# Graph network on Trainium2: first-layer edge outputs laid out by feature and then edge tile

## Chip, cores and metric

One NeuronCore of a Trainium2 chip (trn2). Times are device microseconds of one execution of the whole program; the less, the better. Engines: PE = TensorE, DVE = VectorE, ACT = ScalarE, POOL = GpSimd, SP = SyncE, which here only issues DMAs.

## What is computed

Two graph layers over N = 3125 nodes with 32 features and E = 53125 edges, sorted by target node `dst`, all in fp32. Only the first layer matters here. For every edge it forms a tensor product of the features of its two nodes with weights that a small network makes out of the edge's 10 attributes, and sums the results by target:

```python
h = 2.0 ** 0.5 * relu(emb @ W1 / 10.0 ** 0.5)
w = (h @ W2 / 16.0 ** 0.5).reshape(E, 7, 16, 8)
s_out = PW_S * (einsum('eu,euw->ew', xs, wa_s) + INV_SQRT3 * einsum('eui,ei,euw->ew', xv, y1, wb_s))
g_out = PW_S * (...)                                   # the same with wa_g, wb_g
v_out = PW_V * (...)                                   # 8 vectors of 3 components
s_act = TANH_GAIN * tanh(s_out)
gates = TANH_GAIN * tanh(g_out)
edge_ftr = concatenate([s_act, (gates[:, :, None] * v_out).reshape(E, 24)], axis=1) * norm[:, None]
return segment_sum(edge_ftr, edge_dst, num_segments=N)
```

`s_out` and `g_out` are 8 numbers per edge, `v_out` is 8 x 3. Before and after each layer come layer norms and a residual; the second layer is an attention layer with 8 heads and a feed-forward part.

## The kernel before

The edges are padded to 128 x 416: partition p holds 416 edges in a row, and column j over all 128 partitions is "edge tile" j. Four tiles make a chunk (c, 104 of them), two chunks a pair (m, 52), four chunks a group of 16 tiles (g or i, 26). The first layer runs over the chunks; the order of the work is written out by hand on every engine, and the engines meet at semaphores alone.

POOL gathers the source rows, one indirect DMA per tile (L357, 416 times), into a ring of 8 chunks. ACT copies them into rows (`place_sources`, L838 and L840, chunk c + 3 in turn c) and does the same with the target rows (`place_targets`, L827 and L829). DVE adds for a pair the part along the edge's direction (`along_n`, L527, L529, L533). PE turns a chunk of rows (`turn`, L1067), ACT takes them out of PSUM (`take_turned`, L847) and the hidden layer's output too (`take_hidden`, L854). PE applies the weights in three units (`units`, L1087), DVE multiplies each with the hidden values (`product`, L548: 128 x 1024, three per chunk), PE sums over the hidden dimension (`sum_hidden`, L1097), which gives for a pair of chunks 32 feature rows x 512 in four quarters of the partitions. ACT takes these (`take_features`, L861), PE turns them back so that edges are on partitions (`turn_back`, L1108), and the result stands in one PSUM bank (`back`), 128 x 512: four blocks of 128 columns, one per tile t of a chunk, each with two halves (the two chunks of the pair) of two times 32 columns, of which 24 are used.

From there on come the lines that the change touches:

- `take_tiles(m)` (ACT, L863 to L874): two copies (one per chunk of the pair) of 128 x 192 from `back` into `tp_out`, 48 numbers per edge, for 16 tiles, in two buffers. It waits for `tiles_back` (PE) and, from g = 2, for `post_read` and `gates_out` two groups ago; it raises `tiles_out`. PE's `turn_back` waits for `tiles_out` of the pair before, and so does `along_sum`.
- `gates(g)` (ACT, L881): tanh of the first 16 numbers into `sg`.
- `along_sum(g)`, `vectors(g)` (DVE, L556 and L560): `vbuf` = the direction times numbers 16 to 23, plus numbers 24 to 47. 128 x 384 each.
- `scalar_messages(g)` (DVE, L568 and L569): `sg` times the edge's weight, the first 8 into `msg`, the other 8 into `sgn`.
- `vector_messages(g)` (DVE, L574): `vbuf` times `sgn` into features 8 to 31 of `msg`.
- `running_sums0(g)` (DVE, L579): a scan over `msg`, which is held by feature and then tile, with a first column for what is carried over: 32 x 17. The scan wants it in this order. `take_sums0` (ACT, L890, L891) brings the sums to edge order for the store to memory and carries the last column on.

DVE's order within a group i is `after_product` (L581): behind product (q, o) of chunk 4i + q come `along_n` at (0, 2) and (2, 2), `spread_starts` (a second scan, L539) at (1, 2), `along_sum` of group i - 1 at (1, 1), `vectors` at (2, 1), `scalar_messages` at (3, 1), `vector_messages` and `running_sums0` at (3, 2). ACT's order is the loop at L903: at odd q first `take_tiles`, at q = 1 `gates` behind it, then `place_sources`, `take_turned`, `take_hidden` for the next chunk and the rest. PE's order is the loop at L1114: two units, a sum at even chunks, `turn` of the next chunk, at odd chunks `turn_back`, the third unit, the hidden layer of the next chunk, a sum. What stands behind the last group (L605 to L609, L924 to L928) has no products to run beside.

The layouts before: `tp_out` is tile, number (48 dense floats per tile); `vbuf`, `sg` and `sgn` are tile, component, feature; `msg` is feature, tile. So the DVE lines that write `msg` write it across its order.

Of the kernel before, what the change touches and what calls it, by code (L numbers as in the profile page):

```python
# [22 lines left out]
ALU = mybir.AluOpType  # L23
ACT = mybir.ActivationFunctionType
# [3 lines left out]
P = 128  # L28
# [9 lines left out]
U = 8  # L38
TC = 4
CE = TC * P  # L40
NCH = J // TC
RING = 4
# [6 lines left out]
OUTS = 48  # L49
# [15 lines left out]
def tensor_network(nc, x, src, dst_ext, dst_ends, emb, vec, weight, w1rep, w_units, w_units_e, unit_kinds, sum_k, ident, tri,  # L65
# [13 lines left out]
    with ExitStack() as ctx:  # L79
# [10 lines left out]
        def views(area, sizes, start=0):  # L90
            got, at = [], start
            for s in sizes:
# [7 lines left out]
        msg = msg_.rearrange("p (c j) -> p c j", c=C)  # L100
# [8 lines left out]
        pr_, xt_, hid_, emb_, g_, v_, sg_, sgn_, fm_, wu_, wue_, kinds_, sumk_, w1_, vn_ = views(  # L109
            area_b, [4 * 2 * UNITS * CE, 2 * CE, 2 * CE, RING * CE, 2 * 16 * OUTS, 16 * 24, 16 * 16, 16 * 8, 2 * CE,  # L110
                     2 * P, 2 * P, 4, UNITS * C, P, 2 * TC * S3 // 2])
# [3 lines left out]
        mlp_rows = slice(V_AT + 32, V_AT + 32 + EMB)  # L115
        emb_ring = emb_[mlp_rows, :].rearrange("p (s e) -> p s e", s=RING)
        w1_s = w1_[mlp_rows, :]
        tp_out = g_.rearrange("p (s t c) -> p s t c", s=2, c=OUTS)
        vbuf = v_.rearrange("p (t k w) -> p t k w", t=16, k=3)
        sg = sg_.rearrange("p (t w) -> p t w", t=16)  # L120
        sgn = sgn_.rearrange("p (t w) -> p t w", t=16)
        by_feature = fm_.rearrange("p (s e) -> p s e", s=2)
        w_u, w_ue = (v.rearrange("p (r n) -> p r n", r=2) for v in (wu_, wue_))
        sumk_s = sumk_.rearrange("p (v n) -> p v n", v=UNITS)
# [14 lines left out]
        vec_, wt_, r_, dlo_, dhi_, dbf_ = views(area_e, [3 * J, J, J, J, J, J])  # L139
        nvec = vec_.rearrange("p (i j) -> p i j", i=3)  # L140
# [18 lines left out]
        m, pen17 = ([v.rearrange("p (h j) -> p h j", h=HEADS) for v in vs] for vs in (m_, pen_))  # L159
        dif = [v.rearrange("p (k h j) -> p k h j", k=2, h=HEADS) for v in (dif0_, dif1_)]  # L160
        w = [v.rearrange("p (h j) -> p h j", h=HEADS) for v in (w0_, w1_)]
# [44 lines left out]
        turned_x, hidden_p, back, features = tp[:, 0, :], tp[:, 1, :], hp, po  # L206
# [19 lines left out]
        post_read, gates_out, gates_read, scanned0, msg_carried = (  # L226
            sem("post_read"), sem("gates_out"), sem("gates_read"), sem("scanned0"), sem("msg_carried"))
# [165 lines left out]
        def _(dve):  # L393
            step = Steps(dve, dve_step)
# [65 lines left out]
            for k in range(2):  # L460
                ins = dve.tensor_copy(hist_rows[:, k, B64 * k:B64 * k + B64], po[0:2 * A, 0:B64])
# [16 lines left out]
            first = dst_s[:, 1:2]  # L478
# [15 lines left out]
            for k in (1, 2):  # L494
                step(dve.tensor_tensor(dlo_, nvec[:, k, :], nvec[:, k, :], ALU.mult))
                ins = dve.tensor_tensor(r_, r_, dlo_, ALU.add)
# [23 lines left out]
            n_of = lambda cols: nvec[:, :, cols].rearrange("p i t -> p t i").unsqueeze(3)  # L520
# [27 lines left out]
                dve.tensor_tensor(prod[:, c % 4, ORDER[o]], rep[:, n % 2], hid[:, c % 2, :].unsqueeze(1).to_broadcast([P, 2, CE]),  # L548
                                  ALU.mult).then_inc(prod_done, 1)

            out_of = lambda g, first, n: tp_out[:, g % 2, :, first:first + n]
            weight_of = lambda g: wt_[:, 16 * g:16 * g + 16].unsqueeze(2).to_broadcast([P, 16, 8])

            def along_sum(g):
                dve.wait_ge(tiles_out, 2 * g + 2)
                step(dve.tensor_tensor(vbuf, n_of(slice(16 * g, 16 * g + 16)).to_broadcast([P, 16, 3, 8]),  # L556
                                       out_of(g, 16, 8).unsqueeze(2).to_broadcast([P, 16, 3, 8]), ALU.mult))

            def vectors(g):
                dve.tensor_tensor(vbuf, vbuf, out_of(g, 24, 24).rearrange("p t (k w) -> p t k w", k=3), ALU.add).then_inc(post_read, 1)  # L560

            to = msg[:, :, 1:17].rearrange("p c t -> p t c")

            def scalar_messages(g):
                dve.wait_ge(gates_out, g + 1)
                if g > 0:
                    dve.wait_ge(msg_carried, g)
                dve.tensor_tensor(to[:, :, 0:8], sg[:, :, 0:8], weight_of(g), ALU.mult)  # L568
                dve.tensor_tensor(sgn, sg[:, :, 8:16], weight_of(g), ALU.mult).then_inc(gates_read, 1)  # L569

            def vector_messages(g):
                dve.wait_ge(gates_read, g + 1)
                dve.wait_ge(post_read, g + 1)
                step(dve.tensor_tensor(to[:, :, 8:32].rearrange("p t (w k) -> p t k w", k=3), vbuf,  # L574
                                       sgn.unsqueeze(2).to_broadcast([P, 16, 3, 8]), ALU.mult))

            def running_sums0(g):
                dve.wait_ge(masks_ready, g + 1)
# [55 lines left out]
            for k in range(2):  # L634
                step(dve.tensor_tensor(att_s[:, k, :], att_s[:, k, :], wgat_s[0:C, :], ALU.mult))
                ins = dve.reduce_sum(vatt[:, 8 * k:8 * k + 8], att_s[:, k, :].rearrange("p (h c) -> p h c", c=C), AX.X)
# [29 lines left out]
            for h in range(HEADS):  # L666
                ins = dve.tensor_tensor_scan(d8[:, :, h], same_prev[:], d8[:, :, h], carry_in[:, h:h + 1], ALU.mult, ALU.add)
# [113 lines left out]
        def _(act):  # L781
# [81 lines left out]
            def take_tiles(m):  # L863

                g = m // 2
                act.wait_ge(tiles_back, m + 1)
                if g >= 2:
                    act.wait_ge(post_read, g - 1)
                    act.wait_ge(gates_out, g - 1)
                for half in range(2):  # L870
                    to = tp_out[:, g % 2, TC * (2 * m % RING + half):TC * (2 * m % RING + half) + TC, :]
                    ins = act.activation(to.rearrange("p t (k n) -> p t k n", k=2),  # L872
                                         back[:].rearrange("p (t h k n) -> p t h k n", t=TC, h=2, k=2)[:, :, half, :, 0:3 * U], ACT.Copy)
                ins.then_inc(tiles_out, 1)  # L874

            def gates(g):
# [3 lines left out]
                    act.wait_ge(gates_read, g)  # L880
                act.activation(sg, out_of0(g), ACT.Tanh, scale=PW_S).then_inc(gates_out, 1)  # L881

            out_of0 = lambda g: tp_out[:, g % 2, :, 0:16]

            def take_sums0(g):

# [387 lines left out]
```

## Time and profile before

| | us |
|---|---|
| median of 3 runs | 1503.41 (1503.29 to 1505.26) |
| the profiled execution, its own time | 1501.04 |
| its span in the trace | 1498.9 |
| first layer's edge loop, in the trace | about 130 to 711 |

The profile is of one execution. The page gives the busy time of every engine; the timeline gives each instruction with its start and length, from the span's start, and in brackets how long the engine stood idle before it and what released it. Instructions of an engine overlap by some 0.1 us, so from one start to the next is what an instruction holds the engine for. "x2" are two alike in a row. The granted PE clock is at its full 2.4 GHz throughout the loop.

### The profile page before, as it was taken

What the parts mean: (1) busy time and instruction counts of PE and PEld (TensorE: products, weight loads), DVE (VectorE), ACT (ScalarE), POOL (GpSimd) and SP (SyncE); (2) the same over time, 40 slices, a digit from 0 to 9 for tenths busy, and PEclk for the clock granted to TensorE, in tenths of its full rate; (3) what the DMA queues carried; (4) which work ended last, traced back from release to release, by engine and by line L of the source; (5) the groups of instructions that cost most, each with busy time, mean ns of one, the idle gap of its engine ahead of it and who ended that gap; (6) DMA issues with size and microseconds to landing.
All of it is one profiled execution on the core that took longest, in us unless ns stands there. A gap on an engine that the chain in (4) does not pass through costs nothing.

```text
span 1498.9 us, 13832 instructions
## 1 busy us (share of the span) xinstructions
PE 665.1 (44%) x4227; PEld 307.8 (21%) x4227; DVE 1091.5 (73%) x1195; ACT 722.4 (48%) x1165; POOL 959.4 (64%) x944
## 2 busy tenths in 40 slices
PE   3905899999999999997030000000000000000375
PEld 3901333333333333332030000000000000000273
DVE  7633899999999999998030478877777787784442
ACT  0003555555555555553010167667677776666021
POOL 3077777777777777770617777777777777751600
PEclk9999999999999999999555555555555555555585
DMA  8001111111111111110011124333444433334300
GB/s 299 11 11 38 32 43 39 38 44 37 38 45 37 44 40 44 38 31 24 18 20 53 18 79 137 110 116 132 139 139 139 139 128 105 125 134 182 86 10 11
DMA packets 62813, 110.65 MB, mean 74 GB/s; under 512 B 34993, under 2 KB 50205, under 8 KB 59034
## 3 DMA queue, kind: packets, MB, share of 16 engines
q1 hardware_dynamic: 32362, 88.15, 16.2%
q0 software_dynamic: 30384, 21.69, 8.4%
q8 instruction: 31, 0.51, 0.1%
q14 instruction: 36, 0.29, 0.1%
HBM read 34.44 MB, written 75.45 MB: 73 GB/s over the span
## 4 chain that ended last, share of the span: by engine, by line
POOL 30%; PE 25%; issue 20%; DVE 17%; ACT 4%; DMA 2%; SPq 1%; POOLq 0%; DVEq 0%; ACTq 0%
POOL area_b L372 25%; PE banks L1087 9%; DVE area_b L548 6%; PE banks L1097 4%; PE banks L1050 3%; PE banks L1067 2%; DVE area_b L527 2%; DVE area_a L574 1%; POOL at_starts L350 1%; DVE area_b L704 1%; POOL agg L342 1%; POOL at_starts L366 1%; ACT area_a L985 1%; DVE area_b L529 1%; ACT area_a L827 1%
## 5 line engine op out<-in xcount | busy, mean ns | idle before, releaser
L357 POOL DMA_INDIRECT area_a<-node_table,src_s x416 | 439.6, 1057 | 126.8 <-issue 119.5
L372 POOL DMA_INDIRECT area_b<-src_table,src_s x416 | 398.1, 957 | 126.8 <-issue 126.8
L548 DVE TENSOR_TENSOR area_b<-banks,area_b 128x1024 f32<-128x1024 f32 x312 | 370.3, 1214 | 19.6 <-PE banks L1087 16.2
L1087 PE MATMUL banks<-area_b 32*128 32x512 f32 x1248 | 289.9, 652 | 18.7 <-DVE area_b L548 13.7
L1159 PE MATMUL banks<-ident_s,chain_area 128*8 128x128 f32 x1 | 0.4, 376 | 595.1 <-DVE chain_area L717 595.1
L704 DVE TENSOR_TENSOR_SCAN area_b<-banks,area_b 128x1122 f32<-128x1122 f32 x104 | 250.6, 2469 | 0.1
L985 ACT ACTIVATE area_a<-area_b 128x2112 f32<-128x2112 f32 x52 | 203.7, 3920 | 0.0
L1097 PE MATMUL banks<-area_b 128*32 128x512 f32 x1248 | 166.8, 608 | 0.0
L962 ACT ACTIVATE banks<-area_e 128x1056 f32<-128x1056 f32 x104 | 106.9, 1043 | 59.7 <-DVE area_b L704 59.6
L1087 PEld LDWEIGHTS banks<-area_b 32*128 32x128 f32 x1248 | 93.8, 186 | 151.5 <-DVE area_b L548 51.5
L693 DVE TENSOR_TENSOR area_b<-banks,area_e 128x4096 f32<-128x4096 f32 x26 | 115.0, 4423 | 13.6 <-ACT area_a L985 12.2
L1159 PEld LDWEIGHTS banks<-ident_s,chain_area 128*8 128x8 f32 x1 | 0.1, 83 | 595.2 <-DVE chain_area L717 595.2
L847 ACT ACTIVATE area_b<-banks 128x512 f32<-128x512 f32 x104 | 61.5, 591 | 118.3 <-PE banks L1067 118.3
L1075 PE MATMUL banks<-area_b 10*128 10x512 f32 x208 | 117.2, 643 | 0.0
L1067 PE MATMUL banks<-ident_s,area_a 128*128 128x128 f32 x416 | 69.6, 291 | 78.4 <-DVE area_a L533 75.4
L674 DVE TENSOR_TENSOR area_e<-area_b,area_a 128x128 f32<-128x128 f32 x26 | 10.4, 401 | 108.1 <-DMA area_b<-src_table,src_s 108.1
L941 ACT ACTIVATE area_e<-area_e 128x128 f32<-128x128 f32 x26 | 8.0, 309 | 161.1 <-DVE area_e L684 161.1
L854 ACT ACTIVATE area_b<-banks 128x512 f32<-128x512 f32 x104 | 61.8, 594 | 44.4 <-PE banks L1075 44.4
L1067 PEld LDWEIGHTS banks<-ident_s,area_a 128*128 128x128 f32 x416 | 44.5, 143 | 165.8 <-issue 94.5
L872 ACT ACTIVATE area_b<-banks 128x192 f32<-128x192 f32 x104 | 28.7, 328 | 91.1 <-PE banks L1108 91.1
L342 POOL DMA_INDIRECT agg<-sums,end_i x25 | 24.9, 998 | 45.9 <-DMA sums<-area_a 38.6
L350 POOL DMA_INDIRECT at_starts<-area_e,start_i x25 | 25.8, 1033 | 42.1 <-DVE end_i L473 34.8
(214 smaller groups left out, 1161.1 us busy)
## 6 DMA issues: line engine op xcount, KB each, us to landing
sums<-area_a SPq DMA_DIRECT2D x26, 2176.0 KB, 6.9
at_starts<-area_a SPq DMA_DIRECT2D x1, 6656.0 KB, 21.6
area_a<-node_table,src_s POOLq DMA_INDIRECT x416, 2.4
area_a<-at_starts SPq DMA_DIRECT2D x26, 256.0 KB, 2.8
sums<-area_a SPq DMA_DIRECT2D x26, 256.0 KB, 2.0
area_b<-src_table,src_s POOLq DMA_INDIRECT x416
area_b<-emb SPq DMA_DIRECT2D x104, 20.0 KB
at_starts<-area_a SPq DMA_DIRECT2D x1, 1664.0 KB, 25.4
```

What stands on the lines that cost most here:

```text
L357: pool.indirect_dma_start(xs_ring[:, c % AHEAD, j % TC, :], None, node_table0, bass.IndirectOffsetOnAxis(ap=src_s[:, j:j + 1], axis=0)).th ...
L372: pool.indirect_dma_start(rows1[:, g % SLOTS, j % 16, :], None, src_table1, bass.IndirectOffsetOnAxis(ap=src_s[:, j:j + 1], axis=0)).then_ ...
L548: dve.tensor_tensor(prod[:, c % 4, ORDER[o]], rep[:, n % 2], hid[:, c % 2, :].unsqueeze(1).to_broadcast([P, 2, CE]), ALU.mult).then_inc(pr ...
L693: dve.tensor_tensor(z[k][:, :, 0:C, 1:17], x_by_c[k].unsqueeze(1).to_broadcast([P, HEADS, C, 16]), w[k].unsqueeze(2).to_broadcast([P, HEAD ...
L704: dve.tensor_tensor_scan(of, f_[n % 2], of, 0.0, ALU.mult, ALU.add).then_inc(scanned1, 1)
L854: act.activation(hid[:, c % 2, :], hidden_p, ACT.Relu, scale=(2.0 / 10.0 / K) ** 0.5).then_inc(hidden_ready, 1)
L962: act.activation(f[n % 2][:, :, :, 1:17], dif[g % 2][:, 1, 2 * q:2 * q + 2].unsqueeze(2).to_broadcast([P, 2, C1, 16]), ACT.Exp).then_inc(d ...
L985: act.activation(sums1_by_edge[k][:, :, rows], z_[k].rearrange("p (n j) -> p j n", j=17)[:, 1:17, rows], ACT.Copy).then_inc(z_taken, 1)
L1067: ins = pe.transpose(turned_x[:, P * t:P * t + P], x_rows[:, c // RING % 2, TC * (c % RING) + t, :], ident_s[:])
L1075: pe.matmul(hidden_p, w1_s, emb_ring[:, c % RING, :], start=True, stop=True).then_inc(hidden_done, 1)
L1087: ins = pe.matmul(rep[:, n % 2, k, :], w_u[rows, slot, :], x_t[rows, c % 2, :], start=True, stop=True)
L1097: ins = pe.matmul(features[C * tile:C * tile + C, :], sumk_s[:, r, :], prod[:, (2 * m + tile // 2) % 4, r, tile % 2, :], start=o == 0, sto ...
```

## The change

`tp_out`, `vbuf`, `sg` and `sgn` keep their sizes and places, and are held by feature and then tile: 16 tiles are now the innermost dimension. `take_tiles` writes `tp_out` so: its innermost dimension goes over the four tiles of a chunk, one element in each 128-column block of the PSUM bank, and four dense floats in the output. `gates` reads the first 16 x 16 as one dense piece. `along_sum`, `vectors`, `scalar_messages` and `vector_messages` run with the 16 tiles innermost, in their inputs and in what they write to `msg`; the weight and the direction are read along the tiles and broadcast over the features. The order of the work, the waits and the number of instructions and elements are as before.

```diff
--- before.py
+++ after.py
@@ -115,10 +115,10 @@
         mlp_rows = slice(V_AT + 32, V_AT + 32 + EMB)
         emb_ring = emb_[mlp_rows, :].rearrange("p (s e) -> p s e", s=RING)
         w1_s = w1_[mlp_rows, :]
-        tp_out = g_.rearrange("p (s t c) -> p s t c", s=2, c=OUTS)
-        vbuf = v_.rearrange("p (t k w) -> p t k w", t=16, k=3)
-        sg = sg_.rearrange("p (t w) -> p t w", t=16)
-        sgn = sgn_.rearrange("p (t w) -> p t w", t=16)
+        tp_out = g_.rearrange("p (s c t) -> p s c t", s=2, c=OUTS)
+        vbuf = v_.rearrange("p (k w t) -> p k w t", t=16, k=3)
+        sg = sg_.rearrange("p (w t) -> p w t", t=16)
+        sgn = sgn_.rearrange("p (w t) -> p w t", t=16)
         by_feature = fm_.rearrange("p (s e) -> p s e", s=2)
         w_u, w_ue = (v.rearrange("p (r n) -> p r n", r=2) for v in (wu_, wue_))
         sumk_s = sumk_.rearrange("p (v n) -> p v n", v=UNITS)
@@ -548,31 +548,29 @@
                 dve.tensor_tensor(prod[:, c % 4, ORDER[o]], rep[:, n % 2], hid[:, c % 2, :].unsqueeze(1).to_broadcast([P, 2, CE]),
                                   ALU.mult).then_inc(prod_done, 1)
 
-            out_of = lambda g, first, n: tp_out[:, g % 2, :, first:first + n]
-            weight_of = lambda g: wt_[:, 16 * g:16 * g + 16].unsqueeze(2).to_broadcast([P, 16, 8])
+            out_of = lambda g, first, n: tp_out[:, g % 2, first:first + n, :]
+            weight_of = lambda g: wt_[:, 16 * g:16 * g + 16].unsqueeze(1).to_broadcast([P, 8, 16])
 
             def along_sum(g):
                 dve.wait_ge(tiles_out, 2 * g + 2)
-                step(dve.tensor_tensor(vbuf, n_of(slice(16 * g, 16 * g + 16)).to_broadcast([P, 16, 3, 8]),
-                                       out_of(g, 16, 8).unsqueeze(2).to_broadcast([P, 16, 3, 8]), ALU.mult))
+                step(dve.tensor_tensor(vbuf, nvec[:, :, 16 * g:16 * g + 16].unsqueeze(2).to_broadcast([P, 3, 8, 16]),
+                                       out_of(g, 16, 8).unsqueeze(1).to_broadcast([P, 3, 8, 16]), ALU.mult))
 
             def vectors(g):
-                dve.tensor_tensor(vbuf, vbuf, out_of(g, 24, 24).rearrange("p t (k w) -> p t k w", k=3), ALU.add).then_inc(post_read, 1)
-
-            to = msg[:, :, 1:17].rearrange("p c t -> p t c")
+                dve.tensor_tensor(vbuf, vbuf, out_of(g, 24, 24).rearrange("p (k w) t -> p k w t", k=3), ALU.add).then_inc(post_read, 1)
 
             def scalar_messages(g):
                 dve.wait_ge(gates_out, g + 1)
                 if g > 0:
                     dve.wait_ge(msg_carried, g)
-                dve.tensor_tensor(to[:, :, 0:8], sg[:, :, 0:8], weight_of(g), ALU.mult)
-                dve.tensor_tensor(sgn, sg[:, :, 8:16], weight_of(g), ALU.mult).then_inc(gates_read, 1)
+                dve.tensor_tensor(msg[:, 0:8, 1:17], sg[:, 0:8], weight_of(g), ALU.mult)
+                dve.tensor_tensor(sgn, sg[:, 8:16], weight_of(g), ALU.mult).then_inc(gates_read, 1)
 
             def vector_messages(g):
                 dve.wait_ge(gates_read, g + 1)
                 dve.wait_ge(post_read, g + 1)
-                step(dve.tensor_tensor(to[:, :, 8:32].rearrange("p t (w k) -> p t k w", k=3), vbuf,
-                                       sgn.unsqueeze(2).to_broadcast([P, 16, 3, 8]), ALU.mult))
+                step(dve.tensor_tensor(msg[:, 8:32, 1:17].rearrange("p (w k) t -> p k w t", k=3), vbuf,
+                                       sgn.unsqueeze(1).to_broadcast([P, 3, 8, 16]), ALU.mult))
 
             def running_sums0(g):
                 dve.wait_ge(masks_ready, g + 1)
@@ -868,9 +866,9 @@
                     act.wait_ge(post_read, g - 1)
                     act.wait_ge(gates_out, g - 1)
                 for half in range(2):
-                    to = tp_out[:, g % 2, TC * (2 * m % RING + half):TC * (2 * m % RING + half) + TC, :]
-                    ins = act.activation(to.rearrange("p t (k n) -> p t k n", k=2),
-                                         back[:].rearrange("p (t h k n) -> p t h k n", t=TC, h=2, k=2)[:, :, half, :, 0:3 * U], ACT.Copy)
+                    to = tp_out[:, g % 2, :, TC * (2 * m % RING + half):TC * (2 * m % RING + half) + TC]
+                    ins = act.activation(to.rearrange("p (k n) t -> p k n t", k=2),
+                                         back[:].rearrange("p (t h k n) -> p h k n t", t=TC, h=2, k=2)[:, half, :, 0:3 * U], ACT.Copy)
                 ins.then_inc(tiles_out, 1)
 
             def gates(g):
@@ -880,7 +878,7 @@
                     act.wait_ge(gates_read, g)
                 act.activation(sg, out_of0(g), ACT.Tanh, scale=PW_S).then_inc(gates_out, 1)
 
-            out_of0 = lambda g: tp_out[:, g % 2, :, 0:16]
+            out_of0 = lambda g: tp_out[:, g % 2, 0:16, :]
 
             def take_sums0(g):
```

## Rows read from the trace of the kernel before

**Rows 1.** The page, part 1: busy time (share of the span) and instructions of an engine.

```profile
PE 665.1 (44%) x4227; PEld 307.8 (21%) x4227; DVE 1091.5 (73%) x1195; ACT 722.4 (48%) x1165; POOL 959.4 (64%) x944
```

**Rows 2.** Busy us (x instructions) by stretch: length, PE, PEld, DVE, ACT, POOL, clock, DMA.

```profile
166.90:694.00 527.10, 484.71 (x3072) 175.28 (x3072) 500.24 (x601) 293.47 (x717) 397.25 (x373) 1.00 0.17 39
```

**Rows 3.** Timeline of DVE, one group: start us, length us, line, shapes, [idle before <- releaser].

```profile
304.98 0.56 DVE L527 TENSOR_TENSOR area_b<-area_a,area_e 128x384 f32<-128x384 f32 x1 [0.81 <-ACT area_a L829]
...
308.51 0.36 DVE L568 TENSOR_TENSOR area_a<-area_b,area_e 128x128 f32<-128x128 f32 x1
308.72 0.27 DVE L569 TENSOR_TENSOR area_b<-area_b,area_e 128x128 f32<-128x128 f32 x1
308.91 1.21 DVE L548 TENSOR_TENSOR area_b<-banks,area_b 128x1024 f32<-128x1024 f32 x1
310.05 0.88 DVE L574 TENSOR_TENSOR area_a<-area_b 128x384 f32<-128x384 f32 x1
310.96 1.29 DVE L579 TENSOR_TENSOR_SCAN area_a<-area_a 128x544 f32<-128x544 f32 x1
312.17 3.65 DVE L548 TENSOR_TENSOR area_b<-banks,area_b 128x1024 f32<-128x1024 f32 x3
...
319.25 0.55 DVE L556 TENSOR_TENSOR area_b<-area_e,area_b 128x384 f32<-128x384 f32 x1
```

**Rows 4.** Timeline of PE, the same group.

```profile
306.38 0.66 PE L1067 MATMUL banks<-ident_s,area_a 128*128 128x128 f32 x4 [1.03 <-DVE area_a L533]
...
313.42 0.70 PE L1087 MATMUL banks<-area_b 32*128 32x512 f32 x2 [0.53 <-DVE area_b L548]
...
320.39 1.42 PE L1087 MATMUL banks<-area_b 32*128 32x512 f32 x6
...
321.12 0.19 PEld L1087 LDWEIGHTS banks<-area_b 32*128 32x128 f32 x2 [0.43 <-DVE area_b L548]
```

**Rows 5.** Groups of instructions of DVE, by shape: count, busy us, mean ns, idle before.

```profile
L574 DVE TENSOR_TENSOR area_a<-area_b 128x384 f32<-128x384 f32 x26 | 22.8, 878 | 0.0
...
L560 DVE TENSOR_TENSOR area_b<-area_b 128x384 f32<-128x384 f32 x26 | 14.2, 548 | 0.0
```

**Rows 6.** The same for ACT; last, the one execution of L642 (ns min/median/max).

```profile
L847 ACT ACTIVATE area_b<-banks 128x512 f32<-128x512 f32 x104 | 61.5, 591 | 118.3 <-PE banks L1067 118.3
...
L872 ACT ACTIVATE area_b<-banks 128x192 f32<-128x192 f32 x104 | 28.7, 328 | 91.1 <-PE banks L1108 91.1
L890 ACT ACTIVATE area_a<-area_a 128x512 f32<-128x512 f32 x26 | 28.4, 1091 | 2.9 <-DVE area_a L579 2.9
...
L642 DVE COPY area_e<-banks x1: 366/366/366, 772.7 to 772.7; 128x200 f32<-128x200 f32 x1
```

**Rows 7.** Timeline of ACT, around `take_tiles` at q = 1.

```profile
318.26 0.55 ACT L872 ACTIVATE area_b<-banks 128x192 f32<-128x192 f32 x2 [1.38 <-PE banks L1108]
...
319.49 0.57 ACT L847 ACTIVATE area_b<-banks 128x512 f32<-128x512 f32 x1
...
320.44 0.30 ACT L838 ACTIVATE area_a<-area_a 128x128 f32<-128x128 f32 x1
```

**Rows 8.** Timelines of ACT and DVE behind the last group.

```profile
707.34 0.55 ACT L872 ACTIVATE area_b<-banks 128x192 f32<-128x192 f32 x2 [0.75 <-PE banks L1108]
...
707.92 0.56 DVE L556 TENSOR_TENSOR area_b<-area_e,area_b 128x384 f32<-128x384 f32 x1 [1.10 <-ACT area_b L872]
```

**Rows 9.** Timeline of POOL, gathers of source rows; last, the page's DMA issues.

```profile
299.18 1.85 POOL L357 DMA_INDIRECT area_a<-node_table,src_s  x1 [0.30 <-ACT area_a L840]
...
314.56 0.94 POOL L357 DMA_INDIRECT area_a<-node_table,src_s  x1 [0.30 <-issue]
...
496.95 0.94 POOL L357 DMA_INDIRECT area_a<-node_table,src_s  x1 [0.30 <-ACT area_a L840]
...
517.88 0.95 POOL L357 DMA_INDIRECT area_a<-node_table,src_s  x1 [0.30 <-ACT area_a L840]
...
area_a<-node_table,src_s POOLq DMA_INDIRECT x416, 2.4
```


## The prediction

> **What bounds the kernel now.** I read the busy times first [rows 1]: VectorE (DVE) is the busiest engine, but only with 73%, so no share of the whole span says what a saving is worth. Next the busy time of the stretch in which the first layer's 16-tile group repeats without change, 24 times [rows 2]: 527.1 / 24 = 21.96 us a group, DVE busy for 500.2 / 24 = 20.84 of it, TensorE (PE) for 20.20, GpSimd (POOL) for 16.6, ScalarE (ACT) for 12.2. Two engines at 95% and 92%: the order of the work within a group must be read, not the shares.
>
> So I followed one group on DVE in order of time [rows 3]. DVE stands still once: 0.81 us ahead of L527, until ACT's L829 is done. From there, 304.98, it runs without a gap to L556 at 319.25 and the product behind it. PE in the same group [rows 4]: it waits 1.03 us for L533 (`along_ready`) ahead of the turn at 306.38, and 0.53 us for the product of 312.17 ahead of L1087 at 313.42. Its weight load for the next unit at 321.12 is again released by DVE's product. Read together: from 304.98 to 321.1, 16 us, DVE sets the pace. Then PE's matmuls, a turn, and ACT's `take_hidden` and `place_targets` do, until DVE's 0.81 us wait ends one group after it did the time before. Everything of DVE before 321 is on the path, and of DVE behind it (the scan L539, L560) up to 0.81 us is not.
>
> **The change part by part.** It moves four small tiles from (edge tile, feature) to (feature, edge tile) and alters no count: seven lines execute as often as before, with the same elements, waits and increments. No DMA is touched and no wait is added or moved. What changes is how each instruction steps through memory.
>
> L574, vector messages. Now its output is written with a step of 51 floats, since `msg` is already by feature. It takes 879 ns for 384 elements, while L560, the same 384 elements with a dense output, takes 548 [rows 5]. Afterwards the output runs along 16 tiles in 64-byte pieces, and both inputs are dense. I take L560's time: 331 ns saved. L574 is followed by L579, which waits for its end (310.05 + 0.88 = 310.93, next start 310.96), so all of it is on DVE's path [rows 3].
>
> L568, scalar messages. Step of 17 floats in the output, 0.36 us, against 0.27 for L569 with the same elements and a dense output [rows 3]. But starts count here, not durations: L568 starts at 308.51, L569 at 308.72, the product at 308.91. L568 holds DVE for 0.21 and L569 for 0.19, and what is longer in L568 overlaps with L569. Saved: 0.02 by the starts, 0.09 by the durations. I take 0.02.
>
> L556, L560 and L569 read or write the same tiles and already run at the dense rate (548 ns for 384 elements in each of the first two; the broadcast is only moved to another dimension). Saved: 0. L881, the tanh, reads 16 dense elements per tile now and 256 dense ones after: 0.
>
> L872, `take_tiles`, pays for all this. Now it copies 192 elements from PSUM in dense pieces of 24, 328 ns [rows 6]. Afterwards the innermost dimension walks the tiles, with 512 bytes between one PSUM element and the next, and the output is in dense pieces of four. No row of the trace has a PSUM read with a step. Bounds: the low end is no cost, as for the PSUM copy L642, 200 elements in pieces of 8 out of 16, 366 ns, about 1 ns an element beside some 170 of fixed time [rows 6]. The upper one is what a step costs ACT in SBUF: L890 reads `msg` with a step of 68 bytes, 1091 ns for 512 elements, against 591 for the dense L847, so 0.98 ns more per element; for 192 elements x = 0.19 us more per instruction [rows 6]. A gain is excluded, as the reads are dense now. I take x = 0.19 since a step is nearer to a step than pieces of 8 are.
>
> As to what pages say of it: L890 against L847 is a step that doubles the cost of an element. In the Trainium skill, "Advanced Engine Details and Errata", section "Memory Cachelines", SBUF works in lines of 16 bytes and needs two hits in a line, and PSUM has lines of 8 bytes, so that consecutive elements should come in dense pairs. By that rule the new output of L872 (four floats, one line) costs nothing, L574 loses its penalty, and L872's input gets one with every element. The SBUF half agrees with L574 and L890; the PSUM half is not shown here, and would put L872 at or above my x.
>
> What hides x? There are two pairs of L872 in a group. The tight one is at q = 1 [rows 7]: the pair runs 318.26 to 318.81, L881 follows, and L847 (`turned_out`) starts at 319.49, ends at 320.06, for PE's L1087 at 320.39 [rows 4]. On the other side L556 waits for `tiles_out`, and starts at 319.25 [rows 3]. L556 can start 0.03 us after a pair's end (707.34 + 0.55 = 707.89, start 707.92 [rows 8]), so DVE has 319.25 - 318.84 = 0.41 us in hand, and PE 0.30 plus what its next unit waits for DVE anyway. The pair grows by 2x = 0.38 us, just under 0.41: cost 0, and without that cover 0.38 us a group. The pair at q = 3 has more room, as no L881 stands between it and L847 there. Behind L872 on ACT's queue are L881, the source copies L838 and L840, L847 and L854; only L847 has less than 0.5 us in hand.
>
> Does the saving arrive? L568 and L574 lie between L533 (306.3) and the product at 312.17, for whose end PE waits 0.53 us at 313.42. PE cannot start there before its turn is done, so up to 0.53 us can be gained, and 0.35 is less. Then the whole of PE's next stretch shifts with DVE. Late next is PE itself, 0.18 us behind.
>
> Sum: L574 runs 26 times. The 24 of groups 0 to 23 lie in the steady part: 24 x (0.33 + 0.02) = 8.4 us. Of the last two, one is covered (DVE waits 1.10 us after it for L872, [rows 8]) and the last is on the path, -0.35, but so is the last L872 pair, +0.38: about 0. Made against the profiled execution (1501.0 us, span 1498.9 us, 2.1 us around it) this gives 1492.6. The median of the runs shown, 1503.4, is 2.4 above that execution, and I take the saving off the median: 1503.4 - 8.4 = 1495.0. If PSUM steps are free and L568's durations count, it is 24 x 0.42 + 0.42 = 10.5, so 1492.9.
>
> **The rivals.** (a) PSUM's step is dear: slower. One mechanism: L872's element costs so much that `tiles_out` and `turned_out` become late at q = 1. The price per group is 2x - 0.41, the saving 0.35, so it turns at x = 0.38 us, that is L872 at 0.71 us, double the SBUF penalty. With triple the SBUF penalty, x = 0.57: 24 x (1.14 - 0.76) = 9.1 us and 0.8 in the tail, 1513.3. For it: no row shows such a read, and the page names a shorter line for PSUM. Against it: every step of ACT in SBUF costs about 1 ns an element and no more (L890). Beyond that point 8%; between 0.2 and 0.38 a part of the saving is lost, 1496 to 1503, 9%.
>
> (b) The gathers become the bound. POOL seems to have no slack: in the stretch of [rows 2] it is busy for 397 us with 373 gathers, with 0.30 us ahead of each [rows 9], together 509 of 527 us. A gather takes 0.94 us alone, but the one of 299.18, which falls into DVE's scan L539, takes 1.85 [rows 9]. Were that a floor, DVE would run ahead of the gathers by 0.35 us a group until the lead is gone. The lead: the gather of 314.56 lands 2.4 us later, at 317.0, and is read at 320.44 by L838 [rows 7, 9], 3.5 us. The saving would end at 3.5: 1499.9. Against it: from 496.95 to 517.88, when a gather starts just ahead of the scan, 16 of them take 20.93 us [rows 9]; POOL is held back by the scan only because it has caught up with it. New group 21.63 us, floor 20.93. 7%. What the Trainium skill says ("SBUF — State Buffer", section "SBUF: two separate sides") is that GpSimd and a VectorE instruction with two SBUF inputs lock each other out of a shared port pair; the 1.85 us agrees, and by that rule a shorter L574 helps POOL.
>
> (c) The change doesn't do what it says: L574's 879 ns come from something else than the output's step (its input reads, or the short run of the access pattern), and it stays. 1503.4, within 0.2%. L568 against L569 speaks against it, the same inputs and only the output other. 5%.
>
> (d) More than forecast: shorter L574 also frees POOL and PE, or L556 and L560 shorten with a 16-long innermost run. Below 1492. 5%.
>
> **How the numbers follow.** Main case, 1492 to 1496.5, 66%; (a) 17%, (b) 7%, (c) 5%, (d) 5%. The forecast is the main case's 1495.0. 0.2%, 3.0 us, is what a measurement of this kernel can tell from no change. Faster by more: the main case, (d), most of (b)'s and half of (a)'s partial losses: 0.66 + 0.05 + 0.04 + 0.05 = 0.80. Slower by more: (a) with x above 0.43 (50x = 21.6), 0.06. Same: the rest, 0.14. The range goes from 1491.5 down to where (d) begins, and up through the partial losses and (b) to 1500.5; what is beyond is (c), the dear half of (a) and part of (d), under 2 in 10.
>
> **What would show it.** L574 at about 550 ns and L568 at about 280; L872 at 330 to 520 ns; a group of 21.6 us; DVE's only stop still ahead of L527; PE's wait at L1087 down from 0.53 to 0.18; L556 still without a wait. Wrong, if L556 waits for L872 for more than 0.1 us a group (a), if L838 waits for a DMA beyond the first groups (b), or if L574 stays near 880 (c).

## The result, and the profile after

| | before | changed | ratio of the means, 95% interval |
|---|---|---|---|
| medians of 6 and 6 runs | 1503.35 us | 1492.42 us | 0.9929 (0.9910 to 0.9948) |
| later, medians of 11 and 6 runs | 1505.10 us | 1494.75 us | 0.9939 (0.9925 to 0.9952) |
| the profiled executions, own time (span) | 1501.04 (1498.9) | 1493.28 (1491.1) | |

The changed kernel is faster by 0.6 to 0.7%; 1492.42 lies in the range of 1491.5 to 1500.5, 0.9 us above its lower end, and the gain of 10.9 us (10.35 in the later runs) stands against 8.4 forecast. Busy times on the page, and over the steady stretch (its columns as in [rows 2]):

```profile
PE 666.0 (45%) x4227; PEld 309.2 (21%) x4227; DVE 1083.0 (73%) x1195; ACT 722.7 (48%) x1165; POOL 951.2 (64%) x944
```

```profile
166.90:684.00 517.10, 483.01 (x3064) 174.93 (x3056) 490.56 (x599) 292.36 (x713) 390.18 (x374) 1.00 0.18 40
```

DVE lost 8.5 us of busy time and POOL 8.2; PE and ACT stayed within 1 us. The timeline of DVE, in one group, against [rows 3]:

```profile
301.40 0.56 DVE L527 TENSOR_TENSOR area_b<-area_a,area_e 128x384 f32<-128x384 f32 x1 [0.81 <-ACT area_a L827]
...
304.93 0.28 DVE L566 TENSOR_TENSOR area_a<-area_b,area_e 128x128 f32<-128x128 f32 x1
305.13 0.28 DVE L567 TENSOR_TENSOR area_b<-area_b,area_e 128x128 f32<-128x128 f32 x1
305.33 1.22 DVE L548 TENSOR_TENSOR area_b<-banks,area_b 128x1024 f32<-128x1024 f32 x1
306.46 0.55 DVE L572 TENSOR_TENSOR area_a<-area_b 128x384 f32<-128x384 f32 x1
307.04 1.29 DVE L577 TENSOR_TENSOR_SCAN area_a<-area_a 128x544 f32<-128x544 f32 x1
...
315.34 0.55 DVE L556 TENSOR_TENSOR area_b<-area_e,area_b 128x384 f32<-128x384 f32 x1
...
323.03 0.56 DVE L527 TENSOR_TENSOR area_b<-area_a,area_e 128x384 f32<-128x384 f32 x1 [0.79 <-ACT area_a L827]
```

From one L527 to the next it is 323.03 - 301.40 = 21.63 us. L572 (L574 before) takes 0.55 us where it took 0.88, and the next scan starts 0.58 us after it instead of 0.91. L566 (L568) is 0.28 us instead of 0.36, but holds DVE for 0.20 instead of 0.21. L556 has no wait, and the stop ahead of L527 is 0.80 us as before. PE in the same group, against [rows 4]; then by shape L572, against L574 in [rows 5], and the copy whose PSUM reads now go in steps of 512 bytes, against [rows 6]:

```profile
302.80 0.66 PE L1065 MATMUL banks<-ident_s,area_a 128*128 128x128 f32 x4 [1.02 <-DVE area_a L533]
...
309.51 0.70 PE L1085 MATMUL banks<-area_b 32*128 32x512 f32 x2 [0.20 <-DVE area_b L548]
```

```profile
L572 DVE TENSOR_TENSOR area_a<-area_b 128x384 f32<-128x384 f32 x26 | 14.2, 546 | 0.0
```

```profile
L870 ACT ACTIVATE area_b<-banks 128x192 f32<-128x192 f32 x104 | 28.7, 328 | 91.0 <-PE banks L1106 91.0
```

PE still waits 1.02 us for L533, and its second wait is down from 0.53 to 0.20. L572 takes 546 ns. L870 takes 328 ns, to the nanosecond what L872 took, and the tanh (L879) takes 0.42 us as before.

Where did the time of the profiled pair go? The boundaries are scans of DVE; first the kernel before, then the changed one:

```profile
166.88 1.28 DVE L539 TENSOR_TENSOR_SCAN area_a<-area_a 128x544 f32<-128x544 f32 x1
...
672.73 1.28 DVE L539 TENSOR_TENSOR_SCAN area_a<-area_a 128x544 f32<-128x544 f32 x1
...
711.01 1.29 DVE L579 TENSOR_TENSOR_SCAN area_a<-area_a 128x544 f32<-128x544 f32 x1
```

```profile
165.26 1.28 DVE L539 TENSOR_TENSOR_SCAN area_a<-area_a 128x544 f32<-128x544 f32 x1
...
663.46 1.28 DVE L539 TENSOR_TENSOR_SCAN area_a<-area_a 128x544 f32<-128x544 f32 x1
...
701.07 1.29 DVE L577 TENSOR_TENSOR_SCAN area_a<-area_a 128x544 f32<-128x544 f32 x1
```

Up to the scan of group 1, which is ahead of the first changed message, 1.62 us are gained without a known cause in the change; in the later profile of the changed kernel this scan starts at 163.51. Then 23 groups take 505.85 us before and 498.20 after, 7.65 less, 0.33 a group; from there to the last scan 38.28 and 37.61, 0.67 less. So 8.3 us come from the stretch that the change touches. Behind it 787.9 us before and 790.0 after, 2.1 us given back by code that the change doesn't touch. That part differs between executions of one kernel: in the later profile of the changed kernel (span 1491.9) the last scan starts at 699.24, and 792.7 us follow.

### The profile page after: what moved, and what is told of

Its sections match the earlier page's. It is cut to its first block, busy times and chain, and to the rows that moved or that the text cites. A ratio compares the mean times of both kernels' runs of the same rounds, so it can differ in the third digit from the quotient of the medians.

```text
span 1491.1 us, 13832 instructions
## 1 busy us (share of the span) xinstructions
PE 666.0 (45%) x4227; PEld 309.2 (21%) x4227; DVE 1083.0 (73%) x1195; ACT 722.7 (48%) x1165; POOL 951.2 (64%) x944
## 4 chain that ended last, share of the span: by engine, by line
POOL 30%; PE 25%; issue 20%; DVE 17%; ACT 4%; DMA 2%; SPq 1%; POOLq 0%; DVEq 0%; ACTq 0%
POOL area_b L372 26%; PE banks L1085 9%; DVE area_b L548 6%; PE banks L1095 4%; PE banks L1048 3%; PE banks L1065 2%; DVE area_b L527 2%; POOL at_starts L350 1%; DVE area_b L702 1%; POOL agg L342 1%; POOL at_starts L366 1%; ACT area_a L983 1%; DVE area_b L529 1%; ACT area_a L825 1%; DVE area_a L572 1%
## 5 line engine op out<-in xcount | busy, mean ns | idle before, releaser
L357 POOL DMA_INDIRECT area_a<-node_table,src_s x416 | 432.3, 1039 | 126.8 <-issue 124.4
L870 ACT ACTIVATE area_b<-banks 128x192 f32<-128x192 f32 x104 | 28.7, 328 | 91.0 <-PE banks L1106 91.0
## 6 DMA issues: line engine op xcount, KB each, us to landing
at_starts<-area_a SPq DMA_DIRECT2D x1, 6656.0 KB, 21.9
```

What stands on the lines that cost most here:

```text
L357: pool.indirect_dma_start(xs_ring[:, c % AHEAD, j % TC, :], None, node_table0, bass.IndirectOffsetOnAxis(ap=src_s[:, j:j + 1], axis=0)).th ...
```

## The experiments

**Which side of the instruction costs.** The vector messages alone, in the kernel before:

```diff
-step(dve.tensor_tensor(to[:, :, 8:32].rearrange("p t (w k) -> p t k w", k=3), vbuf,
-                       sgn.unsqueeze(2).to_broadcast([P, 16, 3, 8]), ALU.mult))
+step(dve.tensor_tensor(msg[:, 8:32, 1:17].rearrange("p (w k) t -> p k w t", k=3), vbuf.rearrange("p t k w -> p k w t"),
+                       sgn.rearrange("p t w -> p w t").unsqueeze(1).to_broadcast([P, 3, 8, 16]), ALU.mult))
```

> The kernel before, with only the vector messages (L574) iterating with the 16 tiles innermost: the write into msg becomes dense in pieces of 16, but vbuf and sgn stay by tile, so both inputs are now read with a step (24 and 8 floats). Theory (only the write's step cost the 0.33 us): 0.55 us for L574, a group of 21.64 us instead of 21.97, as in the changed kernel, without touching take_tiles. Rival (any step of 64 bytes or more costs DVE, on whichever side): 0.88 us or more, a group of 21.97 us or longer, and the layout of vbuf and sgn is what the gain needs.

Groups by shape:

```profile
L574 DVE TENSOR_TENSOR area_a<-area_b 128x384 f32<-128x384 f32 x26 | 28.3, 1088 | 0.0
```

1.09 us, longer than the 0.88 it replaces; groups of 22.18 us, 1508.9 us in all against 1503.4 (one run each). The theory that the write alone costs falls: the reads with a step cost more here than the write did. The gain needs `vbuf` and `sgn` by feature too. The change moves `tp_out` and `take_tiles` with them; a version that leaves these two by tile was not run.

The reverse, in the changed kernel the messages alone back to the old order:

```diff
-step(dve.tensor_tensor(msg[:, 8:32, 1:17].rearrange("p (w k) t -> p k w t", k=3), vbuf,
-                       sgn.unsqueeze(1).to_broadcast([P, 3, 8, 16]), ALU.mult))
+step(dve.tensor_tensor(msg[:, 8:32, 1:17].rearrange("p (w k) t -> p t k w", k=3), vbuf.rearrange("p k w t -> p t k w"),
+                       sgn.rearrange("p w t -> p t w").unsqueeze(2).to_broadcast([P, 16, 3, 8]), ALU.mult))
```

> The changed kernel, with only the vector messages (its L572) iterating as before, tile outermost and feature innermost: write with a step of 51 floats, and both inputs with a step of 16 floats or more. Everything else is changed. Theory (the write alone counts): 0.88 us again, a group of 21.97 us against 21.64. If reads cost as well and the two add up: above 1.0 us, a group of 22.1 us or more. If this instruction isn't what brought the gain: the group stays at 21.64 us.

```profile
L572 DVE TENSOR_TENSOR area_a<-area_b 128x384 f32<-128x384 f32 x26 | 23.0, 883 | 0.0
```

0.88 us and groups of 21.97 us, as in the kernel before: this one instruction is the change's whole gain in the groups. Reads with a step of 64 bytes added nothing to the write's.

**The steps by themselves.** 23 instructions behind the last group, of this kind:

```diff
+act.activation(spare[:, 1], tr(back, 4), ACT.Copy)         # tr(v, n): "p (t n) -> p n t", t=n
+dve.tensor_tensor(tr(spare[:, 10], 32), hid0, x0, ALU.mult)
```

> The changed kernel with copies and products of 512 or 384 elements behind the last group, each into its own spare place (they add some 20 us there; the total is not what is asked). ACT, 512 elements: PSUM dense, PSUM with a step of 512 bytes (runs of 4), of 8 bytes, of 64 bytes; SBUF dense, the same three steps; SBUF dense with an output step of 64 bytes. DVE, two inputs, 512: dense; output step 64 bytes; first input step 64 bytes; both inputs 64 bytes; PSUM dense, PSUM step 64 and 512 bytes; output step 8 and 16 bytes; then 384 elements: first input with a step of 96 bytes, second with 32 bytes, both (the messages-only run's pattern), both with 64 bytes, both with 96. Theory (a step in SBUF costs from 16 bytes up, one in PSUM nothing): ACT PSUM 0.59 us in all four; ACT SBUF 0.59 dense and at 8 bytes, 1.09 at 64 and 512 bytes. DVE 0.69 dense; output or input step of 64 bytes 1.1; PSUM 0.69 for any step; step 8 bytes 0.69. Rival (PSUM has shorter lines, and the runs of four in the small copy only hid it): ACT PSUM at 8 bytes dense rate, at 64 and 512 bytes 1.0 us or more. For DVE's two inputs: if both steps add up, 1.5 us for both inputs at 64 bytes; if they overlap, 1.1.

Timeline of ACT (512 elements): PSUM dense, steps of 512, 8 and 64 bytes, SBUF dense, steps of 512, 8 and 64 bytes:

```profile
699.66 0.58 ACT L950 ACTIVATE area_b<-banks 128x512 f32<-128x512 f32 x1
700.14 0.59 ACT L951 ACTIVATE area_b<-banks 128x512 f32<-128x512 f32 x1
700.62 0.60 ACT L952 ACTIVATE area_b<-banks 128x512 f32<-128x512 f32 x1
701.09 0.61 ACT L953 ACTIVATE area_b<-banks 128x512 f32<-128x512 f32 x1
701.57 0.65 ACT L954 ACTIVATE area_b<-area_b 128x512 f32<-128x512 f32 x1
702.09 1.09 ACT L955 ACTIVATE area_b<-area_b 128x512 f32<-128x512 f32 x1
703.05 0.68 ACT L956 ACTIVATE area_b<-area_b 128x512 f32<-128x512 f32 x1
703.60 1.08 ACT L957 ACTIVATE area_b<-area_b 128x512 f32<-128x512 f32 x1
```

Timeline of DVE: dense; output step 64 bytes; first input 64; both inputs 64; PSUM input dense; PSUM input 64; output 8; output 16 bytes; then 384 elements: an input with 96 bytes; the reads of the first experiment (96 and 32 bytes); both inputs with 64:

```profile
709.02 0.67 DVE L612 TENSOR_TENSOR area_b<-area_b 128x512 f32<-128x512 f32 x1
709.61 1.02 DVE L613 TENSOR_TENSOR area_b<-area_b 128x512 f32<-128x512 f32 x1
710.47 0.99 DVE L614 TENSOR_TENSOR area_b<-area_b 128x512 f32<-128x512 f32 x1
711.38 1.00 DVE L615 TENSOR_TENSOR area_b<-area_b 128x512 f32<-128x512 f32 x1
712.31 0.68 DVE L616 TENSOR_TENSOR area_b<-banks,area_b 128x512 f32<-128x512 f32 x1
712.91 0.68 DVE L617 TENSOR_TENSOR area_b<-banks,area_b 128x512 f32<-128x512 f32 x1
...
714.10 0.68 DVE L619 TENSOR_TENSOR area_b<-area_b 128x512 f32<-128x512 f32 x1
714.70 1.05 DVE L620 TENSOR_TENSOR area_b<-area_b 128x512 f32<-128x512 f32 x1
715.60 1.07 DVE L624 TENSOR_TENSOR area_b<-area_b 128x384 f32<-128x384 f32 x1
...
717.35 1.09 DVE L626 TENSOR_TENSOR area_b<-area_b 128x384 f32<-128x384 f32 x1
718.36 0.79 DVE L627 TENSOR_TENSOR area_b<-area_b 128x384 f32<-128x384 f32 x1
```

PSUM reads cost the same with every step that was tried, within 0.03 us: ACT 0.58 to 0.61, DVE 0.68 dense, with 64 and with 512 bytes. In SBUF a step of 8 bytes is free within 0.03 us, and for DVE's output one of 16 bytes is not (0.68 against 1.05); two inputs with a step cost no more than one (1.00 and 0.99). The surprise is 96 bytes: 384 elements in 1.07 us, against 0.79 for 64 bytes (the runs along the step are 16 elements long there and 24 here, which these runs do not tell apart). The old `vbuf` has a step of 96 bytes between tiles, and its read pattern by itself takes 1.09 us here (L626), what the first experiment gave.

**The cover of `take_tiles`.** Two, then four more copies ahead of each pair:

```diff
+for d in range(2):                                  # 4 in the second run
+    act.activation(spare[d], back[...][:, d % 2, :, 0:3 * U], ACT.Copy)
 for half in range(2):
```

> The changed kernel, with two more copies of 128 x 192 from the same PSUM bank into spare space ahead of each pair of take_tiles, 0.22 us each from start to start: the pair is ready 0.44 us later. Theory of the prediction: DVE has 0.41 us in hand before along_sum, so the group grows by 0.03 us, 21.64 to 21.67, and the wait before along_sum just begins to show. Rival (no cover, take_tiles on the path): 22.08 us.

> As the run with two more copies, with four: the pair is ready 0.88 us later. Theory: price 0.88 - 0.41 = 0.47 us a group, 22.11 us, along_sum waits 0.47 us for the take_tiles copy in each group; total about 11 us over the changed kernel's. Rival (ACT has more room than DVE's starts show): under 0.1 us a group. Rival (no cover): 22.5 us.

Timelines of DVE, first with two, then with four:

```profile
315.37 2.35 DVE L548 TENSOR_TENSOR area_b<-banks,area_b 128x1024 f32<-128x1024 f32 x2
317.67 0.56 DVE L556 TENSOR_TENSOR area_b<-area_e,area_b 128x384 f32<-128x384 f32 x1
```

```profile
318.13 0.56 DVE L556 TENSOR_TENSOR area_b<-area_e,area_b 128x384 f32<-128x384 f32 x1 [0.40 <-ACT area_b L873]
```

With two, L556 starts 2.30 us after the two products do instead of 2.26, and groups take 21.68 us; with four it waits 0.40 us for L873 and groups take 22.13, 1505.4 us in all, 2 us more than the kernel before beside it. So the cover is 0.41 us within 0.03 (0.44 more cost 0.04 a group, 0.88 more cost 0.49), DVE's place before 321 is on the path, and the rival of a dear step was priced right: it would have turned the change into a loss at the point given.

**What comes next on the path.** In the changed kernel `along_sum` is moved from behind product (1, 1) into the stretch where DVE has time:

```diff
-                if (q, o) == (1, 1):
-                    along_sum(i - 1)
-                elif (q, o) == (2, 1):
+                if (q, o) == (2, 1):
+                    along_sum(i - 1)
                     vectors(i - 1)
```

> The changed kernel with along_sum moved from behind product (1, 1) to just ahead of vectors behind product (2, 1), where the prediction has DVE 0.80 us in hand. Theory (DVE sets the pace up to product (1, 2) and PE is close behind it there): the product ends 0.58 us earlier, PE's second unit can start only 0.19 to 0.3 us earlier because PE's own work before it is dense, and the group falls by 0.1 to 0.3 us, from 21.64 to 21.35 to 21.55; DVE's wait ahead of L527 falls to 0.1 to 0.5 us. If DVE alone sets this stretch: 21.06 us. If PE does: 21.64 us.

DVE's stop; then PE's unit with the product behind which `along_sum` stood, first in the changed kernel, then here; last, two waits of PE here:

```profile
319.92 0.56 DVE L527 TENSOR_TENSOR area_b<-area_a,area_e 128x384 f32<-128x384 f32 x1 [0.27 <-ACT area_a L826]
```

```profile
316.47 1.85 PE L1085 MATMUL banks<-area_b 32*128 32x512 f32 x8
```

```profile
313.74 1.45 PE L1084 MATMUL banks<-area_b 32*128 32x512 f32 x8
```

```profile
306.78 0.70 PE L1084 MATMUL banks<-area_b 32*128 32x512 f32 x2 [0.20 <-DVE area_b L548]
...
321.32 0.66 PE L1064 MATMUL banks<-ident_s,area_a 128*128 128x128 f32 x4 [0.49 <-DVE area_a L533]
```

Groups of 21.25 us, and DVE's stop ahead of L527 is 0.27 us where it was 0.80: 0.39 us gained a group, more than the 0.1 to 0.3 foreseen, and still not the 0.58 that DVE alone would give. The expectation took PE's work there for dense. It was not: half way through its eight matmuls PE waited for the late product, the 0.43 us of L1087's weight load in [rows 4]. Without that wait the eight take 1.45 us instead of 1.85, and these 0.40 are the gain. Now PE works without a gap from its turn at 310.48 to the hidden layer's matmuls that end at 317.85, behind which `take_hidden`, `place_targets` and L527 follow, so PE is next. Timed:

> The along_sum run again, timed. Its group takes 21.25 us against 21.64 for the changed kernel and 21.97 before. Theory (groups alone decide): 24 x 0.39 = 9.4 us under the changed kernel, 24 x 0.72 = 17.3 us under the kernel before: about 1486 us, ratio to before 0.9885. Rival (with the shorter group the gathers fall behind in other executions, as in the targets-first run): near 1492 us, with a spread of several us.

1487.70 us against 1505.10, ratio 0.9890 (0.9875 to 0.9904): this version beats both kernels. Its groups hold at 21.25 us in the profile but for one of 23.9.

Then the 0.80 us stop itself: `place_targets` ahead of `take_turned` at q = 2.

```diff
+                    if q == 2 and i + 1 < G16:
+                        place_targets(i + 1)
                     if c + 1 < NCH:
                         take_turned(c + 1)
                         take_hidden(c + 1)
                     if q == 0 and i >= 2:
                         take_sums0(i - 2)
-                    if q == 2 and i + 1 < G16:
-                        place_targets(i + 1)
```

> The changed kernel, with one thing moved on ACT: at q = 2 place_targets of the next group (L825, L827) is issued ahead of take_turned and take_hidden, where ACT stands idle for 3.0 us. Theory (the second half of a group is set by ACT's order: DVE's 0.80 us wait ahead of L527 is for L827, which queues behind take_hidden): L539 ends at 296.70, the two copies end at 298.1, before ACT's next work at 298.30, so the wait goes, PE's 1.02 us wait for L533 falls to about 0.22, a group takes 20.85 us instead of 21.64, and 24 groups give 19 us: about 1473 us. Rival (PE's own 20.2 us and its waits for products take over at once): 21.2 us a group or more, 1482 us. Rival (the gathers, whose 16 took 20.9 us at their fastest): 21.0 us a group, 1477 us, with ACT's L836 waiting for DMAs toward the end.

The theory fell: 1500.08 us against 1503.02, ratio 0.9986 (0.9972 to 0.9999), so slower than the changed kernel. Its groups vary from 20.7 to 24.6 us, 22.0 on average. Waits of ACT (total us, times, longest), timeline of POOL, and all gathers of the layer (ns min/median/max, first to last start), here and in the run with four more copies:

```profile
ACT area_a L836 <- DMA area_a<-node_table,src_s: 149.0, 67, 4.6
```

```profile
305.51 1.93 POOL L357 DMA_INDIRECT area_a<-node_table,src_s  x1 [0.30 <-issue]
...
315.59 1.85 POOL L357 DMA_INDIRECT area_a<-node_table,src_s  x1 [0.30 <-issue]
```

```profile
L357 POOL DMA_INDIRECT area_a<-node_table,src_s x416: 940/944/1939, 111.7 to 679.5; - x139
```

```profile
L357 POOL DMA_INDIRECT area_a<-node_table,src_s x416: 940/944/1926, 111.5 to 651.7; - x139
```

Here ACT waits 149 us for gathers, and `place_targets` stands right behind these waits on ACT's queue. 416 gathers take 567.8 us, 21.9 per group's 16. In this group two of them fall into a scan of DVE and take 1.93 and 1.85 us. The same gathers in the run with four more copies, whose groups are the longer 22.13 us, take 540.2 us, 20.8 per group. Of the 416, 38 take over 1.4 us in the targets-first run and 2 in the other, so most of the difference lies in the gathers that fall into a scan. It is not all that sets their pace: in the kernel before, 24 take over 1.4 us and the 416 take 564.8, because many others last 0.1 to 0.4 us longer than 0.94. The delay follows the scan's end. The gather of 305.51 starts 0.12 us into a scan and ends 0.76 us behind it; this one of the same run starts 0.45 us into a scan (283.93 to 285.22) and ends 0.76 us behind it too:

```profile
284.38 1.60 POOL L357 DMA_INDIRECT area_a<-node_table,src_s  x1 [0.31 <-issue]
```

To tell the gathers from PE and DVE, every fourth was left out of the targets-first kernel (`place_sources` then waits for three per chunk), so that the first layer's sums are not the reference's:

```diff
 for j in range(J):
     ...
+    if j % TC == TC - 1:
+        continue
```

> The targets-first kernel with every fourth gather of source rows left out (tile 3 of each chunk keeps the zeros that its place in the ring starts with, so the first layer's sums are not the reference's): POOL has 12 gathers in a group, some 16 us. Theory (the gathers, whose 16 take 21.8 us there with two of them held up by DVE's scans, are what took the gain): no waits of L836 for a DMA, DVE no longer waits 0.8 us ahead of L527, group 20.85 us, 1.1 us under the targets-first run's 21.9. Rival (PE and DVE cannot use the earlier targets at all): 21.6 us with the wait moved elsewhere.

```profile
301.11 0.70 PE L1087 MATMUL banks<-area_b 32*128 32x512 f32 x2 [0.19 <-DVE area_b L550]
...
315.22 0.66 PE L1067 MATMUL banks<-ident_s,area_a 128*128 128x128 f32 x4 [0.19 <-DVE area_a L535]
...
321.92 0.70 PE L1087 MATMUL banks<-area_b 32*128 32x512 f32 x2 [0.20 <-DVE area_b L550]
```

Groups of 20.81 us (321.92 - 301.11), no stop of DVE, and PE's two waits down to 0.2 us each: 1473.35 us against 1501.22, one run each. With a quarter of the gathers gone the move gives the group of 20.85 us that its theory had promised; the gathers had taken the gain. And in the changed kernel without the move:

> The changed kernel with the same gathers left out. Theory (in the changed kernel the gathers are not what sets the group): 21.64 us, as with all 416. Rival (they are, now that a group is shorter): under 21.5 us.

21.64 us, so in the changed kernel the gathers set nothing. At last the changed kernel again:

> The changed kernel as it stands, timed again beside the kernel before. Prediction's sum with L872's cost at zero: 24 x 0.34 us in the groups and about 0.35 behind the last, 8.5 us, ratio 0.9943. Rival (the 10.9 us between the first medians are real, and something outside the groups helps as well): ratio 0.9928 or less.

```profile
699.24 1.29 DVE L577 TENSOR_TENSOR_SCAN area_a<-area_a 128x544 f32<-128x544 f32 x1
```

```profile
ACT area_a L836 <- DMA area_a<-node_table,src_s: 38.7, 39, 2.5
```

Ratio 0.9939 (0.9925 to 0.9952), within its interval the sum of 0.9943. In this execution ACT waits for gathers 39 times, 38.7 us together, where in the first profile it waited once, and the groups take the same 21.64 us.

## Why the prediction was right, point by point

- **Where the path lies**: held. The changed trace has DVE's stop of 0.81 us and its place in the group unchanged, and the two runs that delay `take_tiles` and the one that moves `along_sum` move the group as this path says. That no more than PE's 0.53 us can be gained through L574 is not shown: the wait fell by the saving, to 0.20, and no run went further.
- **L574, 331 ns**: measured 332 (878, where the prediction writes 879, to 546), shown to be the whole gain by undoing it alone.
- **L568, 0.02 us held**: 0.01 measured. Taking the durations' 0.09 would have given 0.42 a group and overstated the gain.
- **L872, x = 0.19 us**: this step failed. I took PSUM for SBUF, since a step seemed nearer to a step than L642's pieces of 8 were. Measured, x is 0 (328 ns as before). By the cover it would have cost the groups nothing either, so the sum missed only in the tail, by 0.35 us. The section "Memory Cachelines" of "Advanced Engine Details and Errata" in the Trainium skill ties its PSUM lines to matmuls, and I had carried the rule over to ACT's reads, where it does not hold (0.59 us with a step of 512 bytes, 0.58 dense); its SBUF half agrees with the 8 and 16 bytes measured.
- **The sum**: a group 21.63 forecast, 21.63 measured; 8.4 us against 8.3 in the touched stretch of the profiled pair. That the two are so close is in part luck: the groups gave 0.33 each and not 0.35, some 0.4 us less over 24, and the tail 0.35 more. What the medians show beyond it (10.9 and 10.35) is not settled: both intervals hold 8.4, and what follows the last scan differs by 2 to 5 us between the kernel before and the two profiles of the changed one. The median came out near the end of the range for a reason that no run shows.
- **Rival (b), the gathers**: it did not come in this kernel, but its numbers were wrong. The lead of 3.5 us did not stay: the gather that started 5.9 us ahead of its copy in the kernel before (314.56 and 320.44) starts 3.0 ahead in the changed one (313.49 and 316.52), and in the later profile ACT waits. That wait was the sign named for (b), and it came without the cost, with groups of 21.64 us all the same. Nor is 20.93 us what 16 gathers can be counted on to take: in the targets-first run they took 21.9. The kernel stood nearer to this bound than the 7% said.
- **Rivals (a), (c), (d)**: (a) would have needed a PSUM step that costs, and L870 with its 512 bytes takes 328 ns as before; (c) fell with L572's 546 ns. Of (d), POOL's busy time did fall, by 8.2 us, but the gathers do not set the group here (21.64 us with a quarter of them gone), and L556 stayed at 0.55 us.

## What to carry to other kernels

An instruction is worth its time only at its place in the repeated order: read one group on every engine, note each stop, and the slack of 0.41 or 0.53 us that you find there forecasts both what a saving yields and what a delay costs. Price a layout by the step of each operand: the step with which ACT and DVE read PSUM was free here, so a transposition belongs in the copy out of PSUM. Before the next saving, look at what has no stop at all because it locks onto another engine's rhythm, as the gathers do here: it looks harmless until the group gets shorter than it can follow.

## What the runs showed of the hardware

- Reading PSUM with a step of 8, 64 or 512 bytes took ACT 0.60, 0.61 and 0.59 us for 512 elements, 0.58 dense; DVE 0.68 dense, with 64 and with 512 bytes.
- On DVE what a step in SBUF costs depends on its size. For 512 elements: dense 0.67 us, output step of 8 bytes 0.68, of 16 bytes 1.05, a step of 64 bytes 0.99 to 1.02. For 384 elements: 96 bytes in runs of 16 1.07, which is 0.28 more than 64 bytes in runs of 24.
- A gather that POOL starts 0.1 to 0.2 us into a DVE scan takes 1.85 to 1.93 us instead of 0.94, one that starts 0.45 us into it 1.60, and all end 0.75 to 0.76 us behind the scan. The gathers of a layer took 540 us with 2 that last over 1.4 us, 565 with 24 and 568 with 38.
